# Normalised x turned in 32x32 squares by VectorE and moved by on-chip transfers, in place of TensorE transposes

## What was changed

The X groups leave `ORDER` for all batches but the first. `hn` of the next batch is turned in 32x32 squares by VectorE (`turn_x`, steps 8 to 11), moved between partitions by four 64 KB transfers per token block on the SyncE queue (`move_x`, steps 9, 11, 13, 15), rounded into the high part of `hT` by ScalarE (`x_hi_part`) and subtracted into the low part by GpSimd (`x_lo_part`, both steps 16 to 19). The turned blocks go into a new tile `stage` and the slots of `hn` that came free; the moved ones likewise. The other groups are put in a new order over the three group banks, with `PARTS` to match, and the load of x waits for the low parts.

```diff
--- before.py
+++ after.py
@@ -40,13 +40,15 @@
 
 
 ORDER = (
-    ("L", 0, -2), ("L", 1, -2), ("K", 2, 0), ("L", 2, -2), ("Q", 2, 0), ("L", 3, -2), ("V", 2, 0), ("V", 3, 0),
-    ("K", 3, 0), ("Q", 3, 0), ("G", 0, -1), ("X", 0, 1), ("G", 1, -1), ("X", 1, 1), ("G", 2, -1), ("X", 2, 1),
-    ("X", 3, 1), ("G", 3, -1), ("K", 0, 1), ("Q", 0, 1), ("V", 0, 1), ("V", 1, 1), ("K", 1, 1), ("Q", 1, 1),
+    ("L", 0, -2), ("L", 1, -2), ("K", 2, 0), ("L", 2, -2), ("Q", 2, 0),
+    ("L", 3, -2), ("K", 3, 0), ("Q", 3, 0), ("V", 2, 0), ("V", 3, 0),
+    ("G", 0, -1), ("G", 1, -1), ("G", 2, -1), ("G", 3, -1), ("K", 0, 1),
+    ("Q", 0, 1), ("V", 0, 1), ("V", 1, 1), ("K", 1, 1), ("Q", 1, 1),
 )
-
-
-PARTS = (3, 2, 3, 3, 2, 3, 2, 3) * 4
+BANKS = (0, 1, 0, 1) + (2, 0, 1) * 5 + (2,)
+
+
+PARTS = (3, 3, 3, 2) + (3, 2) * 12 + (2, 2, 3, 2)
 
 X1_STATS = (5, 5, 6, 6)
 X1_RSTD = 7
@@ -57,6 +59,11 @@
 X_RSTD = 30
 X_APPLY = (0, 1, 2, 3)
 X_LOAD = (22, 22, 23, 23)
+X_TURN = (8, 9, 10, 11)
+X_MOVE = (9, 11, 13, 15)
+X_HI = (16, 17, 18, 19)
+X_LO = (16, 17, 18, 19)
+X_FREE = ("V", 2), ("V", 2), ("V", 3), ("V", 3)
 X_FIRST = dict(load=(0, 0, 1, 1), stats=(3, 3, 4, 4), rstd=5, apply=(6, 6, 7, 7))
 ADD_BIAS = (6, 6, 8, 10)
 ADD_BV = (15, 18, 20, 22)
@@ -72,7 +79,8 @@
                    + [("A", m, 0) for m in range(TB)] + [("V", 0, 0), ("V", 1, 0), ("K", 1, 0), ("Q", 1, 0)],
                    (0, 1, 3, 4, 0, 1, 3, 4, 3, 4, 2, 0, 1, 2)))
 AFTER = tuple(zip([("G", i, -1) for i in range(CB)] + [("L", n, -1) for n in range(TB)], (1, 2, 0, 3, 4, 1, 2, 0)))
...
@@ -239,6 +247,7 @@
         PTLO = sb("PTLO", [P, 4, 4, 2 * TB, 32], F32R)
         PTHI = sb("PTHI", [P, 2, 2 * TB, 4, 32], F32R)
         osum = sb("osum", [P, 2, TB, P])
+        stage = sb("stage", [P, 4, TB, 32])
         acc = sb("acc", [P, TB, DIM])
         res = sb("res", [P, TB, DIM])
         H1 = sb("H1", [P, 2, CB, TB, P], F32R)
...
@@ -308,6 +318,18 @@
                 need(eng, pair_added, len(DIRECT) * b + DIRECT.index(p) + 1)
             else:
                 need(eng, att_done, DIVIDED * b + divided(p) + 1)
+
+        def turned_x(t):
+
+            return hn[:, t - 1].rearrange("p (b e) -> p b e", b=4) if t else stage[:].rearrange("p b i r -> p b (i r)")
+
+        def landed_x(t):
+
+            return turned_x(t - 1 if t else TB)
+
+        def tokens(s, t):
+
+            return hT[:, s, :, P * t:P * t + P].rearrange("p i (q r) -> p q i r", q=4)
 
         def nth(group, b):
 
@@ -347,9 +369,18 @@
 
             def load_x(b, t):
 
+                sp.wait_ge(done["X"], CB * b)
+                sp.dma_start(hn[:, t], x_rows[b, :, t]).then_inc(x_loaded[t], 16)
+
+            def move_x(b, t):
+
                 if t == 0:
-                    sp.wait_ge(psum_ready["X"], CB * b)
-                sp.dma_start(hn[:, t], x_rows[b, :, t]).then_inc(x_loaded[t], 16)
+                    sp.wait_ge(x_turned, TB * b)
+                else:
+                    sp.wait_ge(x_landed, 64 * (TB * (b - 1) + t))
+                for q in range(4):
+                    sp.dma_start(landed_x(t)[:, q],
+                                 turned_x(t)[32 * q:32 * q + 32]).then_inc(x_landed, 16)
 
             def exchange(b, k):
 
@@ -377,6 +408,9 @@
                             load_x(b + 1, t)
                         if X_LOAD[t] == n and not nearly and not last:
                             load_x(b + 2, t)
+                    for t in range(TB):
+                        if X_MOVE[t] == n and not last:
+                            move_x(b + 1, t)
                     if n in STORE and not first and not second:
                         store_row(b - 2, STORE[n])
                     if n in LAST_STORE and last:
@@ -421,16 +455,14 @@
                 kind, i, db = group
                 psum = (group_bank + o_bank)[bank]
 
-                if (kind, i) == ("K", 0):
-                    pe.wait_ge(done["X"], CB * (b + db) + c + 1)
-                elif (kind, i) == ("G", 0):
+                if (kind, i) == ("G", 0):
                     pe.wait_ge(h1_done, TB * (b + db) + c + 1)
                 elif (kind, i) == ("L", 0):
                     pe.wait_ge(done["G"], CB * (b + db) + c + 1)
                 if not c:
                     if before is not None:
                         pe.wait_ge(done[before[0]], nth(before, b))
-                    if kind in "KQV" and (kind, i) != ("K", 0):
+                    if kind in "KQV":
                         pe.wait_ge(done["X"], CB * (b + db + 1))
                     elif kind == "X":
                         pe.wait_ge(normed[0], TB * (b + db + 1))
@@ -623,6 +655,12 @@
                 nc.scalar.activation(rows[:, t], rows[:, t], ACT.Relu, bias=ln[n]["var"][:, t:t + 1],
                                      scale=ln[n]["rstd"][:, t:t + 1]).then_inc(normed[n], 1)
 
+            def x_hi_part(b, t):
+
+                act.wait_ge(x_landed, 64 * (TB * (b - 1) + t + 1))
+                act.wait_ge(psum_ready[X_FREE[t][0]], TB * (b - 1) + X_FREE[t][1] + 1)
+                nc.scalar.copy(tokens(HI, t), landed_x(t).rearrange("p q (i r) -> p q i r", r=32)).then_inc(hi_ready["X"], 1)
+
             def h1_hi_part(b, t):
 
                 act.wait_ge(normed[1], TB * b + t + 1)
@@ -649,6 +687,8 @@
                                 h1_hi_part(b - 1, t)
                             if not last and (X_FIRST["apply"] if first else X_APPLY)[t] == n:
                                 ln_apply(0, b + 1, hn, t)
+                            if not last and X_HI[t] == n:
+                                x_hi_part(b + 1, t)
                         if h + 1 < HEADS:
                             exponent(b, h + 1, q)
                         elif not last:
@@ -807,6 +847,16 @@
                 else:
                     normalise_out(b, p)
 
+            def turn_x(b, t):
+
+                dve.wait_ge(normed[0], TB * b + t + 1)
+                nc.vector.sem_inc(dve_gate, 1)
+                if t == 0:
+                    dve.wait_ge(done["X"], CB * b)
+                else:
+                    dve.wait_ge(x_turned, TB * (b - 1) + t)
+                nc.vector.transpose(turned_x(t).rearrange("p b (i r) -> p b i r", r=32), hn[:, t].rearrange("p (i c b) -> p b i c", i=CB, b=4)).then_inc(x_turned, 1)
+
             def ln_stats(n, b, src, t):
                 nc.vector.bn_stats(ln[n]["stats"][:, t], src[:, t]).then_inc(stats_done[n], 1)
 
@@ -845,6 +895,9 @@
                         done_pair = joined(b, n, first)
                         if done_pair:
                             join(*done_pair)
+                        for t in range(TB):
+                            if X_TURN[t] == n and not last:
+                                turn_x(b + 1, t)
                         if not first:
                             ln_x1(b - 1, n)
                         if first:
@@ -974,6 +1027,12 @@
                 need(pool, res_free[t], 16 * b)
                 nc.gpsimd.tensor_tensor(res[:, t], acc[:, t], b1_rows[:], ALU.add).then_inc(res_ready, 1)
 
+            def x_lo_part(b, t):
+
+                pool.wait_ge(hi_ready["X"], TB * b + t + 1)
+                nc.gpsimd.tensor_tensor(tokens(LO, t), landed_x(t).rearrange("p q (i r) -> p q i r", r=32), tokens(HI, t).bitcast(F32),
+                                        ALU.subtract).then_inc(done["X"], 1)
+
             def h1_lo_part(b, t):
 
                 pool.wait_ge(h1_hi, TB * b + t + 1)
@@ -1004,6 +1063,9 @@
                         for t in range(TB):
                             if ADD_BIAS[t] == n:
                                 add_bias(b - 1, t)
+                    for t in range(TB):
+                        if X_LO[t] == n and not last:
+                            x_lo_part(b + 1, t)
                     for t in range(TB):
                         if X1_LO[t] == n and not first:
                             h1_lo_part(b - 1, t)
```

More of the change, by code:

```diff
@@ L74 @@
 AFTER = tuple(zip([("G", i, -1) for i in range(CB)] + [("L", n, -1) for n in range(TB)], (1, 2, 0, 3, 4, 1, 2, 0)))
-AFTER_HAD = ((0, ("L", 3, -2)), (1, ("L", 1, -2)), (2, ("L", 2, -2)))
+AFTER_HAD = tuple((bank, max((place, (g[0], g[1], g[2] - 1)) for place, g in enumerate(ORDER)
+                             if BANKS[place] == bank and g[2] <= 0)[1]) for bank in range(3))
 def parts(group):
@@ L99, in bank_users @@
             if there(g, k[1], k[2], False):
-                had[place % GROUP_BANKS] = g
+                had[BANKS[place]] = g
         had = {bank: (g[0], g[1], g[2] - 1) for bank, g in had.items()}
@@ L111, in quarters @@
         g = INSTEAD.get(g, g) if last else g
-        bank, here = place % GROUP_BANKS, there(g, first, second, last)
+        bank, here = BANKS[place], there(g, first, second, last)
         flat += [(g, bank, had[bank], c, c == parts(g)[-1]) if here else None for c in parts(g)]
@@ L273, in gnn_layers @@
         done = {k: sem(f"{k}_done") for k in "XAKQVGL"}
+        x_turned, x_landed = sem("x_turned"), sem("x_landed")
```

## The program it belongs to

```python
h = jnp.maximum(_layernorm(x, axis=-1), 0.0)
q = (h @ Wq + bq); k = (h @ Wk + bk); v = (h @ Wv + bv)      # 8 heads of 64
scores = einsum('bihd,bjhd->bhij', q, k) / sqrt(64) + mask   # mask from adj
x = x + einsum('bhij,bjhd->bihd', softmax(scores), v)
h = jnp.maximum(_layernorm(x, axis=-1), 0.0)
x = x + norm_adj @ (h @ weight) + bias
```

## Where the time went without the edit

| | value |
|---|---|
| time, median of 3 runs | 2964.53 us (2964.19 to 2964.74) |
| profiled execution, time and span | 2961.07 us, 2959.3 us |
| TensorE (PE) busy | 2888.1 us, 98% |
| VectorE (DVE) busy | 2546.2 us, 86% |
| ScalarE (ACT) busy | 2225.9 us, 75% |
| GpSimd (POOL) busy | 1909.1 us, 65% |
| share of the 16 DMA engines, main queue | 59.5%, 442 MB |
| chain that ended last | PE 92% |

### Profiler output for the unedited kernel

How to read it: one execution, slowest core, us unless ns; L and a number is a source line. 1 busy time by engine, 2 the same in 40 slices (tenths; PEclk the granted TensorE clock), 3 DMA queues, 4 the chain that set the end, 5 groups by cost and what they waited for, 6 DMA issues and landing times.

```text
span 2959.3 us, 58948 instructions
## 1 busy us (share of the span) xinstructions
PE 2888.1 (98%) x16400; PEld 2505.3 (85%) x16400; DVE 2546.2 (86%) x5490; ACT 2225.9 (75%) x4113; POOL 1909.1 (65%) x1127
## 2 busy tenths in 40 slices
PE   5899999999999999999999999999999999999996
PEld 4788888888888888888888888888888888888885
DVE  6888888888888888888888888888888888888883
ACT  4777777777777787778777778777777777777772
POOL 1566666776666676666676667666667666666763
PEclk8999999999999999999999999999999999999998
DMA  5565655665656666556666556656566656566652
GB/s 164 136 150 143 161 145 151 153 164 142 154 148 155 152 159 153 147 146 157 158 147 160 146 145 163 156 143 164 142 153 154 163 143 157 147 150 153 152 145 64
DMA packets 374716, 442.68 MB, mean 150 GB/s; under 512 B 44176, under 2 KB 306320, under 8 KB 374672
## 3 DMA queue, kind: packets, MB, share of 16 engines
q1 hardware_dynamic: 374672, 442.15, 59.5%
HBM read 72.88 MB, written 33.55 MB: 36 GB/s over the span
## 4 chain that ended last, share of the span: by engine, by line
PE 92%; DVE 2%; issue 1%; DMA 1%; SPq 1%; ACT 1%; POOL 1%; DVEq 0%; ACTq 0%; POOLq 0%
PE group_bank L415 57%; PE score_bank L471 15%; PE o_bank L495 15%; PE o_bank L505 2%; PE group_bank L459 2%; SPq L361 1%; DVE blocks L768 1%; DVE score_bank L758 1%; DMA PTLO<-blocks 0%; DMA KS<-KS 0%; POOL PTLO L986 0%; SPq L352 0%; DVE KS L735 0%; PE o_bank L415 0%; DVE stats L811 0%
## 5 line engine op out<-in xcount | busy, mean ns | idle before, releaser
L986 POOL TENSOR_TENSOR PTLO<-PTLO,PTHI 128x1024 fp32r<-128x1024 f32 x512 | 1232.4, 2407 | 764.7 <-ACT PTHI L605 763.9
L598 ACT ACTIVATE score_bank<-score_bank,nmin 128x512 f32<-128x512 f32 x1024 | 678.5, 663 | 421.5 <-DVE nmin L758 409.3
L758 DVE CUSTOM_DVE_ANT_0 score_bank<-score_bank,mask 128x512 f32<-128x512 f32 x1024 | 711.1, 695 | 239.3 <-PE score_bank L471 225.7
L768 DVE STREAM_TRANSPOSE blocks<-score_bank 128x512 f32<-128x512 f32 x1024 | 728.3, 711 | 63.5 <-ACT score_bank L598 58.3
L471 PE MATMUL score_bank<-KS,QS 128*128 128x512 f32 x2048 | 658.1, 403 | 29.8 <-DVE blocks L768 16.0
L605 ACT CAST PTHI<-PTLO 128x1024 fp32r<-128x1024 f32 x512 | 537.0, 1049 | 16.5 <-DMA PTLO<-blocks 9.6
L495 PE MATMUL o_bank<-PTHI,VS 128*128 128x256 f32 x2048 | 540.4, 286 | 6.5 <-POOL PTLO L986 6.4
L495 PE MATMUL o_bank<-PTLO,VS 128*128 128x256 f32 x2048 | 531.6, 281 | 0.0
L495 PEld LDWEIGHTS o_bank<-PTHI,VS 128*128 128x128 f32 x2048 | 388.0, 189 | 42.7 <-POOL PTLO L986 6.3
L495 PEld LDWEIGHTS o_bank<-PTLO,VS 128*128 128x128 f32 x2048 | 386.9, 189 | 31.8
L415 PE MATMUL group_bank<-AT,H 128*128 128x512 f32 x1524 | 400.7, 399 | 13.1 <-POOL H L980 13.0
(11 more groups left out here) (73 smaller groups left out, 3430.4 us busy)
## 6 DMA issues: line engine op xcount, KB each, us to landing
PTLO<-blocks SPq DMA_DIRECT2D x2048, 128.0 KB, 2.7
KS<-KS SPq DMA_DIRECT2D x256, 256.0 KB, 4.1
hn<-in_x_dram SPq DMA_DIRECT2D x128, 256.0 KB, 3.9
acc<-in_x_dram SPq DMA_DIRECT2D x128, 256.0 KB, 2.8
out_dram<-res SPq DMA_DIRECT2D x128, 256.0 KB, 2.6
blocks<-in_L_gnn_Wk_dram SPq DMA_DIRECT2D x1, 1024.0 KB, 8.2
res<-in_L_gnn_Wq_dram SPq DMA_DIRECT2D x1, 1024.0 KB, 10.8
acc<-in_adj_dram SPq DMA_DIRECT2D x1, 1024.0 KB, 10.6
```

The source lines that it names most:

```text
L598: nc.scalar.activation(scores[:], scores[:], ACT.Exp, scale=-1.0, bias=nmin[:, h, i:i + 1], accum_out=sums[:, h, i:i + 1]).then_inc(exp_do ...
L758: nc.vector.tensor_tensor_reduce(scores[:], scores[:], mask[:, i], 1.0, 3.4e38, ALU.add, ALU.min, nmin[:, h, i:i + 1]).then_inc(masked, 1)
L768: nc.vector.transpose(to[:, :, :, i % 2], score_bank[score_place(m)][:].rearrange("p (j c b) -> p b j c", j=TB, b=4)).then_inc(turned, 1)
L986: nc.gpsimd.tensor_tensor(PTLO[:, k % 4], PTLO[:, k % 4].bitcast(F32), PTHI[:, k % 2].rearrange("p m q r -> p q m r").bitcast(F32), ALU.su ...
```

## Expected

The prediction took TensorE alone to bound the kernel: 2964.5 us less 54 us of transposes gives 2910 us, plus 10 us of allowed stall gives 2920 us, range 2904 to 2962.

## Timing with the edit

Slower: a run takes 13.4% more time than it did.

The changed kernel takes 3360.97 us (3359.29 to 3364.45, 4 runs) against 2964.36 us before: ratio 1.134, 95% interval 1.132 to 1.136, so 397 us slower. Against the 2910 us that TensorE alone would leave it is 451 us, or 451 / 31 = 14.5 us in each batch with the new route.

The account below looks back on a forecast made before the run.

Parts of the forecast that it names:

- The transposes off TensorE's path: On TensorE, four transpose groups of 0.44 us leave each batch: 1.75 us a batch, 54 us over 31 batches.
- the moves taken as small: On the SyncE queue, moves add 16 x 64 KB a batch, under a tenth of its load; stall allowed 0.3 us.
- The queue standing until VectorE's fourth turn: SyncE queue stands at step 9 until VectorE's turn in step 11; exchanges wait behind, each landing 2.7 us after issue.
- Engines with room: Per batch VectorE gains 0.2 us on 79.6 of 88 us, GpSimd 5.2 us on 60.6; ScalarE keeps four copies.
- The slower case, 2997 us,: Exchanges 2.8 us late reach TensorE through PTHI and PTLO: 87 us stall less 54, near 2997 us; slower chance 0.12.

## Afterwards

### Why the prediction was wrong

- **The transposes off TensorE's path, 1.75 us a batch, 54 us.** The four groups are gone from TensorE's work. It is the stalls that take this back many times over: the kernel went from 2964 to 3361 us.
- **The step that failed: the moves taken as small, with 0.3 us of stall a batch allowed.** They were weighed by bytes ("under a tenth of what the queue carries"), and no row stood behind the 0.3 us. Their price is the queue's time: each of the 16 transfers a batch takes 0.60 us to issue, whether 64 or 128 KB, so about 10 us, in steps where the same in-order queue has exchanges, loads and stores to issue. With the store put ahead of the moves, the queue spent 20.6 of 22.8 us issuing, and the exchanges of probabilities came late for ScalarE and VectorE. **The main cause, shown by taking the moves out of the changed kernel (ScalarE's rounding then waits for the turns alone): 3064.3 in place of 3361.0 us, so the moves in the SyncE queue make 297 of the 451 us above 2910 us, the time that TensorE's work alone was forecast to take.** With the moves two steps later, a quarter of the transfers took 3127.5 in place of 3324.4 us, so the number of transfers counts. From the other side, the kernel before with 16 unused transfers a batch took 3165.6 in place of about 2962 us, 203 us more, while an exchange still landed 2.7 us after its issue. The loss over 2910 us was 14.5 us a batch, not 0.3.
- **The queue standing until VectorE's fourth turn.** This was foreseen, and seen (7.8 us). But the prediction put the exchanges behind it and not the store of an output row, for which GpSimd then waited 11.1 us. A wait of 4.2 us a batch in the kernel before cost 114 us ahead of that store (one run), and one of 2.9 us cost nothing measurable behind it (2964.5 us, ratio 1.0009, 1.0000 to 1.0019). In the changed kernel neither the held store nor the long standing is the sole cause: the store put ahead gave 3359.0 us, the moves two steps later 3324.4 us, and in the first of these the next jam of the queue is seen in place of the last.
- **Engines with room.** This was mis-sized for VectorE: a turn of x took 1.085 us, not 0.71 us, so four turns for four subtractions of 0.67 us are +1.7 us a batch and not +0.2. An average share also hid that VectorE has no room where the turns are: it was busy 11.72 of the 11.80 us that hold them. GpSimd's low parts took 1.29 us each as forecast, and the prediction saw that GpSimd gets more work in steps 15 to 19 than they are long, but the 0.3 us were to cover that too. With the moves gone, GpSimd was busy 13.4 of 13.5 us around its low parts, and TensorE waited 1.3 us a batch for it. Cutting the low parts to a sliver gave 36 us with all transfers, 67 us with a quarter. With the moves gone, 154 us above 2910 stayed; TensorE's waits for GpSimd and VectorE make 2.7 of these 5.0 us a batch, and how the 154 us divide isn't shown.
- **The price of a stall.** This was left out: after an almost idle stretch of 11 us TensorE ran 8 us at a granted clock of 0.68, which adds 2.6 us to a batch's loss.
- **The slower case, 2997 us,** named the right queue, with a delay of 2.8 us a batch reaching TensorE; the loss that reached it was five times that.

### What to carry to other kernels

Count an in-order DMA queue as an engine: number of transfers times issue time, per step, beside what it has to do there already, and not bytes against bandwidth. For each wait put into such a queue, list what stands behind it and who waits for that; behind the urgent entries it can be free, and mending one jam may only show the next. When the bounding engine is never idle (here TensorE was busy 1998.5 of 2000 us before the change), work taken from it pays only if every in-order neighbour keeps the faster beat in each step, not on average.

### What the hardware showed that was not expected

- Issuing a transfer inside on-chip memory took 0.60 us on the SyncE queue for 64 KB (moves) and for 128 KB (exchanges), but 0.34 us for a 256 KB load of x from HBM. The Trainium skill, "DMA: Bandwidth & Descriptors", section "Issuing engines are not separate DMA queues", says that the time on the sequencer to start a DMA "is usually small relative to the DMA itself". Here 0.60 us of issue stands beside 2.1 us to landing, and four issues (2.5 us) outlast one landing; for short transfers like these the trace doesn't agree.
- The same square turn of 128x512 fp32 took 1.085 us with its source in SBUF and 0.709 us with its source in PSUM, also while GpSimd stood idle (one turn in the midst of GpSimd's wait of 11.14 us took 1.12 us). The Trainium skill, "VectorE: DVE Perf Modes", section "The TRN2 errata — SBUF-src ops pay a fixed extra latency per instruction", lists 58 fixed cycles for SBUF to SBUF and 120 for PSUM to SBUF; as an estimate, these terms would make the SBUF turn the shorter one, and these turns measure the other way round. Whether the 0.376 us between them are a fixed cost isn't shown, and no run isolated the source from the layout of the target.
